# Alternating the two forms of the product with V slot by slot, and fewer waits at the top of the attention stage

## What was changed

Every odd slot takes the float16 form instead of two slots of three, so 36 of a head's 72 products are float32 instead of 24. The 34 search batches go one each into the slots whose product (three slots behind) is float16, instead of being spread by passes. At the phase's top TensorE waits for only the first of GpSimd's fills (a row of ones), and for the others just before the first search batches; the wait for the late loads of Q and K moves from there to slot 12 of each head; ScalarE converts V after its third pair of exponentials and not after the first.

```diff
-in_halves = lambda n: n % 3 != 0
+in_halves = lambda n: n % 2 == 1
...
+LATE_SLOT = 12
...
 def batch_slots():
-    order = list(range(BEGIN_SLOT, NPAIR)) + list(range(END_SLOT))
-    span = [passes_of(n) for n in order]
-    at, slots = 0, []
-    for c in range(NBATCH):
-        while (c + 0.5) * sum(span) >= NBATCH * sum(span[:at + 1]) and at < len(order) - 1:
-            at += 1
-        slots.append(order[at])
-    return slots
+    order = [n for n in (*range(BEGIN_SLOT, NPAIR), *range(END_SLOT)) if in_halves(n - PV_LAG)]
+    return [order[c * len(order) // NBATCH] for c in range(NBATCH)]
...
         @block.gpsimd
         def _(pool):
-            for b in (0, 1):
-                nc.gpsimd.memset(k_sb[b][ROWS:ROWS + 1, :], 1.0).then_inc(filled, 1)
-                pool.wait_ge(filled, b + 1)
+            nc.gpsimd.memset(k_sb[0][ROWS:ROWS + 1, :], 1.0).then_inc(ones_filled, 1)
+            pool.wait_ge(ones_filled, 1)
+            nc.gpsimd.memset(k_sb[1][ROWS:ROWS + 1, :], 1.0).then_inc(filled, 1)
+            pool.wait_ge(filled, 1)
...
         @block.tensor
         def _(pe):
             pe.sem_inc(pv_done, NP_BUF)
-            pe.wait_ge(filled, 7)
             pe_turn(pe, first)
+            pe.wait_ge(ones_filled, 1)
...
                 scored = n + 1 < NIT or not last
+                if k == LATE_SLOT and head < 2:
+                    pe.wait_ge(late_loaded[head], it * LOADS + LOADS)
                 if scored:
                     score_step(it, n + 1, 0)
...
             for n in range(PV_LAG):
                 slot(0, n, searching=False)
-            pe.wait_ge(late_loaded[0], LOADS)
+            pe.wait_ge(filled, 6)
             for k in (*range(BEGIN_SLOT, NPAIR), *range(PV_LAG)):
                 for c in batches_at(k):
                     pe_search(pe, search_base(0, 1), c)
...
                 for x in (0, 1):
                     exp_step(0, n, x)
-                if n == 0:
+                if n == PV_LAG - 1:
                     convert_v(0, 16)
```

More of the change, by code:

```diff
@@ L750, in width_of @@
     return sum(st[3] for st in PAIRS[n % NPAIR][1])
[L753 to L758, removed]
-def batch_slots():
-    order = list(range(BEGIN_SLOT, NPAIR)) + list(range(END_SLOT))
-    span = [passes_of(n) for n in order]
-    at, slots = 0, []
-    for c in range(NBATCH):
-        while (c + 0.5) * sum(span) >= NBATCH * sum(span[:at + 1]) and at < len(order) - 1:
-            at += 1
-        slots.append(order[at])
-    return slots
+def batch_slots():
+    order = [n for n in (*range(BEGIN_SLOT, NPAIR), *range(END_SLOT)) if in_halves(n - PV_LAG)]
+    return [order[c * len(order) // NBATCH] for c in range(NBATCH)]
 BATCH_SLOT = batch_slots()
@@ L859, in attention_phase @@
         filled = sem("filled")
+        ones_filled = sem("ones_filled")
         early_loaded = [sem("early_loaded0"), sem("early_loaded1")]
```

## The computation

```python
xn = layernorm(x)
scores = einsum('bhqd,bhkd->bhqk', Qf, Kf) / sqrt(D)      # Qf, Kf from xn @ W_attn, weighted by feature
probs = softmax(where(causal, scores, -inf), axis=-1)
out = einsum('bhqk,bhkd->bhqd', probs, V)
attn = einsum('btc,oc->bto', out, W_proj)
ffn = ((silu(xn @ gate * gs) * (xn @ up * us)) @ down) * ds
return x + attn + ffn
```

## The kernel as it stood

| what | value |
|---|---|
| median time | 2900.9 us |
| the profiled execution's own time | 2896.72 us |
| its span | 2894.8 us |
| PE busy | 2574.8 us (89%) |
| DVE, ACT, POOL busy | 1672.0, 1563.0, 1395.6 us |
| busy in 1000 to 1400 us: PE, DVE, ACT, POOL | 371.70, 270.36, 288.10, 289.70 us |
| L952, search reduction on DVE | 420 of 2293 ns mean; 377.6 us idle before them, on PE search |
| L1050, subtraction on POOL | 768 of 1705 ns mean |
| granted PE clock, 1000 to 1400 us / 880 to 920 us | 0.99 / 0.67 |

### Profiler output for the unedited kernel

The page is one execution under the profiler, slowest core; times in us unless marked ns, Lnnn a source line. Parts: engine busy times, 40 slices in busy tenths (PEclk is TensorE's granted clock), DMA queues, the critical chain, the costliest instruction groups (busy, mean ns, idle before and its releaser), DMA issues.

```text
span 2894.8 us, 56015 instructions
## 1 busy us (share of the span) xinstructions
PE 2574.8 (89%) x19808; PEld 1121.4 (39%) x19808; DVE 1672.0 (58%) x1340; ACT 1563.0 (54%) x2830; POOL 1395.6 (48%) x846
## 2 busy tenths in 40 slices
PE   3899999999975998998999999999999899796785
PEld 1344444444432434434434344344344344332232
DVE  6633443444344675676766766766667667572543
ACT  4422222222214776776776776777777677564332
POOL 1000000000014776776876777767677678575453
PEclk9999999999997999999999999999999999998897
DMA  7211011101115122122122121121221221203443
GB/s 271 84 61 58 9 56 61 37 25 61 61 26 112 35 59 72 34 63 61 43 68 51 49 68 43 52 75 32 62 68 41 64 54 47 51 19 106 143 134 117
DMA packets 168657, 190.64 MB, mean 66 GB/s; under 512 B 94948, under 2 KB 113892, under 8 KB 168372
## 3 DMA queue, kind: packets, MB, share of 16 engines
q1 hardware_dynamic: 163988, 175.02, 20.7%
q10 hardware_dynamic: 4384, 11.82, 1.3%
HBM read 110.91 MB, written 75.76 MB: 64 GB/s over the span
## 4 chain that ended last, share of the span: by engine, by line
PE 44%; DVE 10%; issue 7%; ACT 3%; POOL 3%; DMA 1%; SPq 1%; ACTq 0%; POOLq 0%
PE scores_out L1096 14%; PE scores_out L1137 10%; PE scores_out L1125 9%; DVE row_max L952 8%; PE search L919 5%; ACT probs L1294 3%; POOL probs_low L1050 2%; PE search L937 2%; PE search L1189 1%; PE search L942 1%; POOL parts L1075 1%; PE scores_out L1101 1%; DVE row_max L956 1%; DVE row_max L962 1%; PE search L926 1%
## 5 line engine op out<-in xcount | busy, mean ns | idle before, releaser
L1294 ACT ACTIVATE probs<-scores_out 128x512 f32<-128x512 f32 (+3 forms) x2304 | 1242.9, 561 | 605.9 <-PE scores_out L1096 361.1
L1050 POOL TENSOR_TENSOR probs_low<-probs 128x1024 f16<-128x1024 f32 (+2 forms) x768 | 1297.9, 1705 | 516.3 <-ACT probs L1294 479.7
L952 DVE TENSOR_REDUCE row_max<-search 128x4 f32<-128x2048 f32 x420 | 963.1, 2293 | 377.6 <-PE search L919 377.6
L1096 PE MATMUL scores_out<-q_sb,k_sb 97*64 97x512 f16 (+3 forms) x4608 | 850.5, 376 | 100.0 <-ACT probs L1294 69.1
L1096 PEld LDWEIGHTS scores_out<-q_sb,k_sb 97*64 97x64 f16 x4608 | 272.0, 108 | 621.9 <-ACT probs L1294 406.6
L1137 PE MATMUL scores_out<-probs,v_parts 128*64 128x512 bf16 (+3 forms) x3072 | 454.8, 366 | 0.0
L1125 PE MATMUL scores_out<-probs,v_sb 128*64 128x512 f32 (+1 forms) x1536 | 416.0, 596 | 0.0
L1034 POOL MEMSET k_sb<- 1x4096 f16 x2 | 7.0, 3507 | 757.2 <-POOLq L58 757.2
L323 PE MATMUL gate_up_ps<-xt_part,gate_up 128*128 128x512 f16 x1536 | 342.3, 381 | 4.3 <-ACT gate L421 3.7
L1137 PE MATMUL scores_out<-probs_low,v_parts 128*64 128x512 f16 (+3 forms) x1536 | 303.4, 356 | 11.0 <-POOL probs_low L1050 11.0
L919 PE MATMUL search<-attn_part,parts 32*128 32x512 f16 x1680 | 167.4, 388 | 71.9 <-DVE row_max L952 46.4
(11 more groups left out here) (135 smaller groups left out, 1859.8 us busy)
## 6 DMA issues: line engine op xcount, KB each, us to landing
out_scratch<-out_sb SPq DMA_DIRECT2D x120, 256.0 KB
qk_scratch<-qk_part SPq DMA_DIRECT2D x128, 128.0 KB, 2.1
v_scratch<-v_rows SPq DMA_DIRECT2D x32, 512.0 KB, 2.6
v_sb<-v_scratch SPq DMA_DIRECT2D x16, 1024.0 KB, 11.6
parts<-out_scratch SPq DMA_DIRECT2D x32, 512.0 KB
attn_part<-qk_scratch SPq DMA_DIRECT2D x30, 512.0 KB
k_sb<-qk_scratch SPq DMA_DIRECT2D x96, 128.0 KB, 2.5
q_sb<-qk_scratch SPq DMA_DIRECT2D x48, 224.0 KB, 3.7
```

What stands on the lines that cost most here:

```text
L952: ins = nc.vector.reduce_max(row_max[:, g * TB:(g + 1) * TB, j], banks[:, :, :], AX.X)
L1050: nc.gpsimd.tensor_tensor(probs_low[:, buf, 0:width], probs[:, n % NP_BUF, 0:width], probs_high[:, n % NP_BUF, 0:width, 1], ALU.subtract)\
L1096: mm = nc.tensor.matmul(bank[h:h + 2 * D, 0:width], k_sb[s][0:ROWS + 1, j * P + h:j * P + h + 2 * D], q_sb[s][0:ROWS + 1, i * QT + q0:(i + ...
L1294: nc.scalar.activation(probs[:, n % NP_BUF, col:col + width], scores[m % BANKS][:, 0:width], ACT.Exp, scale=EXP_SCALE).then_inc(exp_done, 1)
```

## Expected

The prediction took TensorE, issuing almost without a break, to bound the attention phase, with the search chain close behind. From 2901 us it took 19 for the top and 8 for the steady state: about 2873 us, range 2838 to 2908.

## Timing with the edit

The kernel now needs 2.4% less time.

The changed kernel took 2829.78 us, the median of 4 runs (2820.01 to 2831.79), against 2899.62 us before: ratio 0.9755, 95% interval 0.9734 to 0.9777.

What follows compares the result with a forecast made beforehand.

Steps and rivals of the forecast that it cites:

- The top: Start of the attention phase: shorter waits for GpSimd's fills and for late loads, together a gain of 19 us, an estimate.
- The steady state: Slots of the attention loop: added float32 work against better order, with only 8 us of gain kept over some 1100 slots.
- the new pair: A float32 slot followed by a float16 slot with one batch: 2.85 us, or 1.425 us per slot.
- one window of nine old slots: Attention loop before the change: three cycles of three slots took 13.20 us, 1.467 us per slot.
- The 42 us of added float32 work: TensorE in the attention phase: 12 more float32 products per head, 16 heads, 192 passes of 0.22 us, 42 us.
- The way to the other side: Whole kernel: waits stay, 42 us fall on TensorE in full, only 19 us come back: 2924 us; chance of slower 0.17.
- A quarter less subtraction work on GpSimd: GpSimd's subtractions in the attention phase fall from 768 to 576, said to help the last head little.

## Afterwards

### Why the prediction had the side and missed the size

**The main cause.** The kernel became 70 us faster because its 34 search batches per head now come at an even distance of two slots, which is worth about 45 us, and because the top of the attention phase waits less, which is worth 22 us. Even places alone, with the old cycle of float32 and float16 products and the new top, gave 2833.21 us; the new top alone gave 2877.97; the whole change 2829.78. At even places TensorE no longer stands still for the search reduction: 41.2 us of such waits in 1400 us of the kernel before, none listed after.

**The top: right.** The forecast put the shorter waits at the top at 19 us: the queue's transfers about 7 us earlier, and the first search batch no longer behind the late loads. The shift row left 8.43 us earlier in the trace after, and the first search batch began 21.85 us earlier. With the top alone changed the kernel took 2877.97 us against 2899.95, so 22.0 us, and the loop turn stayed at 226.4 us: nothing of the loop's gain came from there.

**The steady state: the term was mis-sized, and for a wrong reason.** The forecast kept 8 us of gain for some 1100 slots; everything but the top came to 48 us (2877.97 to 2829.78). It compared the new pair of slots, 2.85 us or 1.425 per slot, with one window of nine old slots of 1.467 us each, and took the gain to come from the order of the products. The new pair was right: 2.84 us in the trace after. The window was the step that failed. It lay where the batches already had their distance of two slots, and there the change wins nothing: 40 such slots took 57.94 us before and 58.02 us after, about 1.45 per slot in both. The forecast had no term for batches in neighbouring slots, which the window did not show. The old rule placed batches by counted passes and so produced distances of one and of three slots near both ends of a head. A batch one slot behind another still came 2.80 us later, since the reduction of the four banks takes 2.29 us, and TensorE, in program order, stood 0.93 to 0.99 us before the batch; over the next three slots it did not win that back, while VectorE waited. In a head in the middle of the loop the 30 slots outside that stretch took 49.92 us before and 46.31 us after, which is all of the gain. The distances follow from the kernel's text, and the waits stand in the trace of the kernel before, so both could have been read ahead of the run.

Two numbers mislead here. (The forecast's sum, 2901 - 19 - 8, is 2874 and was put at about 2873; nothing hangs on that.) The window's difference of 0.042 us over 1100 slots would have given 46 us, close to the 48 that came, but by luck: the stretch that it was read from gained nothing. And over the 14 heads of the loop the old kernel took 1580.18 us, 1.57 us per slot and not 1.467, but more than half of that excess stayed: the changed kernel takes 1.52.

**The 42 us of added float32 work: right as work, wrong as time.** The forecast counted one more pass in each of 192 products, at 0.22 us, as a cost that order had to win back. Where the batches kept their old places, alternating the products cost 7.8 us (2885.78 against 2877.97): 2.0 us in each loop turn of two heads, of which the last two heads gave 7.0 us back. At even places the loop with alternating products is 0.7 us per turn slower than the one with the old cycle (220.37 against 219.65), about 4 us in 14 heads, where 24 more passes per turn at 0.22 us would be up to 5.3 us. From one transpose to the next within a turn it is not slower at all, 107.07 us against 107.16, the alternating kernel first:

```profile
1197.04 0.29 PE L961 MATMUL search<-ident,head_max 128*32 128x128 f32 x1
...
1304.11 0.29 PE L961 MATMUL search<-ident,head_max 128*32 128x128 f32 x1
1197.76 0.29 PE L961 MATMUL search<-ident,head_max 128*32 128x128 f32 x1
...
1304.92 0.29 PE L961 MATMUL search<-ident,head_max 128*32 128x128 f32 x1
```

So most of the added passes fall into time in which TensorE would have waited; no two batches of a loop turn came closer than 2.79 to 2.80 us in either kernel, and a pair of slots with one batch is no shorter than that. The Trainium skill, "VectorE: DVE Perf Modes", section Side-by-side: where the cycles go for N=2048 bf16, gives about 2293 ns for 2048 bf16 elements at one per cycle with a start cost. The reduction here, of 2048 float32 elements, measured 2293 ns and agrees with it.

**The way to the other side did not come.** It was the loss of the full 42 us with all waits unchanged, 2924 us. Even with the old places kept, where TensorE still waits for the reduction (up to 1.18 us), the kernel took 2885.78 us.

**What stays open.** Whether the alternation of products is worth anything in the end. With even places it changed the time by 3.4 us (2833.21 to 2829.78), and the two intervals overlap. The profiled executions show the last two heads at 400.5 to 412.1 us in the three kernels that alternate and at 411.9 to 416.4 us in the three that do not; at even places that is 15.9 us less, but one execution of each, and that of the changed kernel was about 10 us below its own median. A quarter less subtraction work on GpSimd, of which the forecast expected little, may help there; no run isolated it. Why batches beside the float32 products instead of the float16 ones cost 19 us (2848.69 against 2829.78), with the same even distances, is open too.

### What to carry to other kernels

A side chain that hands one buffer back and forth between TensorE and another engine has a shortest period, here 2.8 us; put its batches into the main stream at equal distances no shorter than that period. Here a distance too short stalled the in-order engine by almost 1 us, and the longer distance behind it did not win that back: four slots took 6.59 us with distances of one and three and 5.59 us with two of two. Before comparing a new steady state with an old one, write down where each batch sits and check that the window of the trace is not the one stretch that was even already. Work added to an engine that waits once per period can cost less than its passes, here 0.7 us per turn for up to 5.3 us of passes; what it costs is read from the period.

### What was not expected

One reduction across partitions on GpSimd, 0.38 us by its record, stands where the first head after the loop is held up. The timeline of GpSimd before the change, with idle times in brackets:

```profile
2494.43 0.38 POOL L1068 PARTITION_ALL_REDUCE w_peak<-w_peak  x1 [7.35 <-issue]
2501.62 2.67 POOL L1050 TENSOR_TENSOR probs_low<-probs 128x384 f16<-128x384 f32 x2 [6.82 <-issue]
```

and what TensorE did meanwhile:

```profile
2502.49 0.42 PE L1137 MATMUL scores_out<-probs_low,v_parts 128*64 128x128 f16 x2 [10.97 <-POOL probs_low L1050]
```

GpSimd was idle 7.35 us before the operation and 6.82 us after it, for nothing that the profile shows, and TensorE waited 10.97 us for the next subtraction. After the change the same place cost 9.53 us of waiting: neither kernel avoids it. That the operation itself brings the idle time with it is read from its place; no run moved it or left it out.
